# Expert tiles of a mixture-of-experts layer taken in pairs: 48-row down products in two row groups, rows turned one step earlier, down weights loaded in parts

## The chip, the cores and the metric

The kernel runs on one core of a Trainium2 chip. Its engines are named PE (TensorE; PEld is its weight load), DVE (VectorE), ACT (ScalarE), POOL (GpSimd) and SP (SyncE, which here only issues transfers). The metric is the device time of one launch in microseconds; lower is better. A step of an engine can wait for a semaphore that another engine, or a transfer that has landed, counts up.

## What is computed

One pre-norm transformer block in float32 on 4,096 tokens of width 256: linear attention with 16 heads first, then the mixture of experts below. The change touches the second part only. T is 4,096, E is 32 experts, M is 176, each token goes to 6 experts, and the shared expert is 352 wide.

```python
g = jnp.einsum('th,ehm->etm', xf, gate_w)
u = jnp.einsum('th,ehm->etm', xf, up_w)
eo = jnp.einsum('etm,emh->eth', jax.nn.silu(g) * u, down_w)
routed = jnp.einsum('te,eth->th', combine, eo)
shared = jax.nn.silu(xf @ sh_gate_w) * (xf @ sh_up_w) @ sh_down_w
return (routed + shared).reshape(b, s, h)
```

The kernel computes `eo` only for the 6 experts that a token has chosen.

## The kernel before

It has three stages. `phase_a` does the attention, the second norm and the routing, span by span of 256 tokens, and POOL scatters each token's row to six places of `rows_d`, an HBM table that is sorted by expert.

`phase_b` is the shared stage: PE runs the shared expert on 5 of its 8 blocks of 512 tokens (`gate_up` at L1365, `down` at L1379), while DVE finishes the routing and makes a table of tiles, and POOL scatters the last rows. A tile is 128 rows of one expert. ACT takes the sigmoid of each gate product (L1237) and also issues, between those sigmoids, the two loads of all down weights into `wd` (L1241): rows 0 to 87 and rows 88 to 175 of every expert, 88 partitions each. SP loads the first four tiles' rows (L1222). The stage ends when all engines have ended their lists.

`phase_c` is the expert loop, 28 rounds of 8 tiles, 224 in all, each round one body of a hardware loop, followed by the last three shared blocks and the final sum. The order of the work on each engine is the order in which it is written. For tile s PE does

- `gate_up(s)`: two products of 353 columns (gate, routing weight and up together), each 128 rows deep, L1680
- `turn_rows(s + 1)`: two transposes of the next tile's rows, L1668
- `turn_hidden(s - 1)`: two transposes of the hidden values of the tile before, L1700
- `down(s - 2)`: two products of 256 columns, each 88 rows deep, L1690

In the trace a float32 product shows as two passes, a transpose as one. ACT takes the sigmoid `sg` after `gate_up` (L1560) and copies both kinds of transposes out of PSUM (`xeT`, L1547; `hT`, L1553). DVE copies the token numbers (L1597), makes `hg` and `h` (L1598, L1601), and copies the output of tile s - 2 to `ye` (`taken`, L1586). POOL adds the 128 rows of `ye` to an accumulator in HBM with an indirect DMA (L1533). There are two accumulators, one for even tiles and one for odd, so before tile s POOL waits for the landing of tile s - 2, then for `ye` of tile s:

```python
apart(pool, added[(s - 2) % SLOTS], 16 * held(*off(r, s, -2)) + 16, passed)
apart(pool, ye_made[s % 2], use(r, s) + 1, passed)
```

`ye` has four buffers: DVE fills one only when the scatter of four tiles before has landed. SP loads the rows of tile s once `h` of tile s - 4 is made (L1480). Which expert a tile belongs to is read from the table by PE's own sequencer (`expert_of`, L1673), one tile ahead, and at the start of a round for two tiles of the round before as well.

## Time and profile before

| what | value |
|---|---|
| device time, 3 runs | 1119.69 us median (1117.71 to 1123.25) |
| device time of the profiled execution | 1119.73 us |
| its span, first to last instruction | 1117.6 us |
| expert loop, first to last `sg` | 482.7 to 1060.7 us |
| PE busy in the span | 1056.3 us (95%) |
| PE's granted clock, mean | 0.982 |
| DMA engines, 560 to 1065 us | 63% busy, 101 GB/s |

The 2.1 us between the device time and the span lie outside the profiled instructions and are taken as unchanged. The first 380 us or so are `phase_a`, the shared stage ends near 478 us, the expert loop fills the time to 1067 us, and the last 50 us are the late shared blocks and the final sum. PE's busy share alone does not tell what bounds a stage; the distances between starts do.

### The profile page before, as it was taken

To read this page: it belongs to the slowest core of one execution; us is meant where nothing else is said; L and a number is where in the kernel's file an instruction comes from. 1 tells how busy PE (TensorE), PEld (TensorE's weight loads), DVE (VectorE), ACT (ScalarE), POOL (GpSimd) and SP (SyncE) were. 2 spreads that over 40 slices of the span, in tenths; PEclk is the share of its full clock that TensorE was granted. 3 is DMA by queue.
4 is the path that set the end of the run, shared out by engine and by line. 5 is a ranking of instruction groups with operands and counts; after the bars stand their busy time and mean duration, and the time that the engine had idled before them with its cause. 6 is when DMAs were issued, how large, how long until landed. Compare 5 with 4: busy or idle time off the path is not lost.

```text
span 1117.6 us, 23763 instructions
## 1 busy us (share of the span) xinstructions
PE 1056.3 (95%) x6260; PEld 777.2 (70%) x6261; DVE 571.3 (51%) x1746; ACT 376.9 (34%) x1018; POOL 542.6 (49%) x448
## 2 busy tenths in 40 slices
PE   7999999999998769989999999999999999999998
PEld 7777777776775435557777777777777777777755
DVE  3557666666666443334444444444444444444445
ACT  3352544544533201123333333333333333333310
POOL 2000744745636276026665566665665656665610
PEclk9999999999999689989999999999999999999999
DMA  8131735736637288336666666666666666666678
GB/s 248 49 108 57 228 123 152 219 115 184 194 100 206 89 248 248 95 65 102 103 103 100 101 105 98 103 103 98 102 102 102 103 103 98 103 102 101 93 203 286
DMA packets 140182, 146.41 MB, mean 131 GB/s; under 512 B 13462, under 2 KB 131958, under 8 KB 140150
## 3 DMA queue, kind: packets, MB, share of 16 engines
q0 software_dynamic: 41472, 54.65, 29.7%
q1 hardware_dynamic: 91456, 84.44, 26.9%
q10 hardware_dynamic: 7222, 6.90, 2.2%
q8 instruction: 19, 0.31, 0.1%
q14 instruction: 13, 0.11, 0.0%
HBM read 69.93 MB, written 76.01 MB: 131 GB/s over the span
## 4 chain that ended last, share of the span: by engine, by line
PE 56%; issue 1%; ACT 0%; DVE 0%
PE pb L1680 24%; PE pb L1690 18%; PE pb L1668 4%; PE pb L1700 4%; PE pb L1719 3%; PE pb L1734 2%; ACT xeT L1547 0%; DVE wgu L1640 0%
## 5 line engine op out<-in xcount | busy, mean ns | idle before, releaser
L1533 POOL DMA_INDIRECT acc_d<-ye,token x224 | 349.2, 1559 | 277.8 <-DVE ye L1586 117.9
L1680 PE MATMUL pb<-wgu,xeT 128*128 x896 | 307.1, 464 | 2.0 <-ACT xeT L1547 1.9
L255 POOL DMA_INDIRECT rows_d<-xp,slots x192 | 186.3, 970 | 224.2 <-issue 154.6
L1690 PE MATMUL pb<-wd,hT 88*128 x896 | 234.5, 384 | 10.4 <-issue 10.2
L1680 PEld LDWEIGHTS pb<-wgu,xeT 128*128 128x128 f32 x896 | 171.7, 192 | 63.8 <-issue 4.6
L1560 ACT ACTIVATE sg<-pb 128x177 f32<-128x177 f32 x224 | 71.5, 319 | 387.5 <-PE pb L1680 387.5
L1690 PEld LDWEIGHTS pb<-wd,hT 88*128 88x128 f32 x896 | 152.1, 190 | 31.5 <-issue 18.6
L1597 DVE COPY token<-xp 128x1 uint32<-128x1 uint32 x224 | 34.4, 154 | 265.8 <-ACT sg L1560 255.7
L940 PE MATMUL pg<-xnT,wqk 128*128 128x256 f32 x512 | 118.0, 382 | 0.0
L1586 DVE COPY ye<-pb 128x256 f32<-128x256 f32 x224 | 95.1, 424 | 44.2 <-PE pb L1690 26.7
L940 PEld LDWEIGHTS pg<-xnT,wqk 128*128 128x128 f32 x512 | 95.0, 190 | 16.9 <-issue 5.2
L1668 PEld LDWEIGHTS pb<-ident,xp 128*128 128x128 f32 x448 | 62.9, 141 | 62.6 <-issue 38.7
L1601 DVE SCALAR_TENSOR_TENSOR h<-hg,sg,pb 128x176 f32<-128x176 f32 x224 | 89.1, 398 | 8.0
L760 DVE TENSOR_TENSOR sT<-pg,cmask 128x1024 f32<-128x1024 f32 x64 | 75.4, 1219 | 30.2 <-PE pg L975 27.8
L1547 ACT ACTIVATE xeT<-pb 128x256 f32<-128x256 f32 x224 | 85.8, 383 | 9.9 <-PE pb L1668 9.7
L1668 PE MATMUL pb<-ident,xp 128*128 128x128 f32 x448 | 85.8, 273 | 2.3 <-PEq L1406 2.3
L1700 PE MATMUL pb<-ident,h 128*88 128x128 f32 x448 | 85.9, 273 | 0.0
L1553 ACT ACTIVATE hT<-pb 88x256 f32<-88x256 f32 x224 | 83.2, 371 | 4.2 <-PE pb L1700 4.1
L1598 DVE TENSOR_TENSOR hg<-pb,sg 128x176 f32<-128x176 f32 x224 | 74.0, 331 | 0.0
L1700 PEld LDWEIGHTS pb<-ident,h 128*88 128x88 f32 x448 | 52.0, 123 | 0.8 <-issue 0.7
L575 ACT ACTIVATE a<-pg,rep 128x256 f32<-128x256 f32 x64 | 30.1, 470 | 61.9 <-PE pg L940 61.5
L975 PE MATMUL pg<-qz,kT 32*128 32x256 f32 x512 | 36.7, 400 | 6.0 <-DVE sT L760 6.0
(202 smaller groups left out, 1034.4 us busy)
## 6 DMA issues: line engine op xcount, KB each, us to landing
xp<-rows_d SPq DMA_DIRECT2D x224, 128.5 KB, 2.5
wgu<-acc_d SPq DMA_DIRECT2D x16, 512.0 KB, 8.1
wgu<-in_L_ffn_gate_w SPq DMA_DIRECT2D x16, 352.0 KB
wgu<-in_L_ffn_up_w SPq DMA_DIRECT2D x16, 352.0 KB
wd<-in_L_ffn_down_w ACTq DMA_DIRECT2D x2, 2816.0 KB
rows_d<-pad_row SPq DMA_DIRECT2D x8, 514.0 KB
xt<-in_L_attn_x SPq DMA_DIRECT2D x16, 256.0 KB, 3.5
xr<-in_L_attn_x SPq DMA_DIRECT2D x16, 256.0 KB, 4.1
```

The lines of the kernel that those rows point to most:

```text
L255: pool.indirect_dma_start(R["rows_d"][:, :], bass.IndirectOffsetOnAxis(ap=R["slots"][:, p, b * ST + t, k:k + 1], axis=0), R["xp"][p][b][:, ...
L760: nc.vector.tensor_tensor(sT[u % 2][:, f, :, :, :], pg[:, :, f * SPAN:(f + 1) * SPAN].rearrange("p r (a m) -> p r a m", m=P), bc(bc(cmask[ ...
L940: ins = nc.tensor.matmul(pg[:, bank(b, o), m * SPAN:(m + 1) * SPAN], wqk[:, 2 * (r // 2) + m, k, (r % 2) * P:(r % 2 + 1) * P], xnT[b][:, k ...
L1533: pool.indirect_dma_start(acc_d[s % 2][:, :], bass.IndirectOffsetOnAxis(ap=token[s][:], axis=0), ye[z][:], None, compute_op=ALU.add).then_ ...
L1547: nc.scalar.activation(xeT[p][:].rearrange("p k t -> p (k t)"), pb[:, p, 0:2 * P], ACT.Copy)\
L1553: nc.scalar.activation(hT[p][:].rearrange("p k t -> p (k t)"), pb[0:MH, 4 + p, 0:2 * P], ACT.Copy)\
L1586: nc.vector.tensor_copy(ye[z][:], pb[:, 6 + s % 2, 0:D]).then_inc(ye_made[s % 2], 1)
L1601: nc.vector.scalar_tensor_tensor(out=h[p][:], in0=hg[p][:], scalar=sg[p][:, M:M + 1], in1=pb[:, 2 + p, M + 1:WIDE], op0=ALU.mult, op1=ALU. ...
L1668: ins = nc.tensor.transpose(pb[:, p, k * P:(k + 1) * P], xe[z][:, k * P:(k + 1) * P], ident[:])
L1680: ins = nc.tensor.matmul(pb[:, 2 + p, 0:WIDE], xeT[p][:, k, :], wgu[:, bass.ds(e, 1), k, :].rearrange("p o c -> p (o c)"), start=(k == 0), ...
L1690: ins = nc.tensor.matmul(pb[:, 6 + p, 0:D], hT[p][:, k, :], wd[0:MH, bass.ds(e, 1), k, :].rearrange("p o d -> p (o d)"), start=(k == 0), s ...
L1700: ins = nc.tensor.transpose(pb[0:MH, 4 + p, k * P:(k + 1) * P], h[p][:, k * MH:(k + 1) * MH], ident[:])
```

## The change

It has three parts.

1. **Pairs and row groups.** The 176 hidden values of a tile are split into 128 and 48 instead of 88 and 88. The tile's `down_main` is one product 128 rows deep. The 48-row rests of an even tile and of the odd tile after it lie side by side in one DVE buffer `hp`, so that one transpose brings the first to partitions 0 to 47 and the second to 64 to 111; a pair so has three transposes instead of four. The two rest products (`down_rest`) are issued one after the other behind the odd tile's `down_main`. For the second one, the 48 down rows of that tile's expert must lie at partitions 64 to 111, so SP loads them from HBM once per odd tile (48 KB) behind the tile's rows, on the same semaphore. `h` of an odd tile is made in two pieces. DVE takes both outputs of a pair in the odd step.
2. **Order.** PE turns the next tile's rows ahead of `gate_up` instead of behind it, ACT copies them ahead of the sigmoid, and PE's sequencer reads the expert numbers ahead of `turn_hidden`. At the end of the loop the second late shared product comes ahead of the last pair's `down_main` and `down_rest`.
3. **Down weights in parts.** ACT issues the down weights in four parts of 8 experts, each as one transfer of 128 partitions and one of 48, behind the second sigmoid of each of the first four shared blocks.

```diff
+                if s % 2:
+                    e = sp.value_load(table_i[0:1, 2, s:s + 1], min_val=0, max_val=E - 1)
+                    sp.dma_start(rest[s // 2], down_w[bass.ds(e, 1), P:M, :].rearrange("o p d -> (o p) d"))\
+                      .then_inc(row_loaded[s], 16)
...
+            def load_down(c):
+                few = slice(c * (E // WD_PARTS), (c + 1) * (E // WD_PARTS))
+                act.dma_start(wd[:, few, 0, :], g["down_w"][few, 0:P, :].rearrange("e p d -> p e d"))\
+                   .then_inc(down_loaded, 16)
+                act.dma_start(wd[0:MR, few, 1, :], g["down_w"][few, P:M, :].rearrange("e p d -> p e d"))\
+                   .then_inc(down_loaded, 16)
...
-                    if (i, s) == (0, 0) and n < 2:
-
-                        act.wait_ge(xs_loaded[n], 16)
-                        act.dma_start(wd[0:MH, :, n, :], g["down_w"][:, n * MH:(n + 1) * MH, :].rearrange(
-                            "e p d -> p e d")).then_inc(down_loaded, 16)
-            act.wait_ge(down_loaded, 32)
+                    if n == 1 and 2 * i + s < WD_PARTS:
+                        load_down(2 * i + s)
+            act.wait_ge(down_loaded, 32 * WD_PARTS)
...
+                        for c0, c1, at in (((0, M, 0),), ((0, P, B_MAIN), (P, M, B_REST)))[p]:
+                            ins = nc.vector.scalar_tensor_tensor(
+                                out=hp[s // 2 % 2][:, at:at + c1 - c0], in0=hg[p][:, c0:c1], scalar=sg[p][:, M:M + 1],
+                                in1=pb[:, 2 + p, M + 1 + c0:M + 1 + c1], op0=ALU.mult, op1=ALU.mult)
+                        ins.then_inc(h_made[p], 1)
+                        if p == 1 and not (first and s < 2):
+                            taken(*off(r, s, -3))
                             taken(*off(r, s, -2))
...
+                def down_main(r, s, e):
                     p = s % 2
                     pe.wait_ge(hT_made[p], use(r, s) + 1)
                     pe.wait_ge(ye_made[p], use(r, s))
+                    nc.tensor.matmul(pb[:, 6 + p, 0:D], hT[p][:, 0:P],
+                                     wd[:, bass.ds(e, 1), 0, :].rearrange("p o d -> p (o d)"), start=True, stop=False)
+
+                def down_rest(s, e):
+
+                    nc.tensor.matmul(pb[:, 6, 0:D], hT[1][0:MR, P:2 * P],
+                                     wd[0:MR, bass.ds(e, 1), 1, :].rearrange("p o d -> p (o d)"),
+                                     start=False, stop=True).then_inc(ye_ready[0], 1)
+                    nc.tensor.matmul(pb[:, 7, 0:D], hT[1][HALF:HALF + MR, P:2 * P], rest[s // 2],
+                                     start=False, stop=True).then_inc(ye_ready[1], 1)
...
+                        if s >= UNROLL:
+                            late_gate_up(0, s - UNROLL)
+                        if not last or s < UNROLL - 1:
+                            turn_rows(*off(r, s, 1))
                         if s < UNROLL:
                             if s == 0:
                                 known[s] = expert_of(r, s)
                             gate_up(r, s, known[s])
-                        if not last or s < UNROLL - 1:
-                            turn_rows(*off(r, s, 1))
-                        if s <= UNROLL and not (first and s == 0):
-                            turn_hidden(*off(r, s, -1))
                         done = off(r, s, -2)
                         if s < 2 and not first:
                             known[s - 2] = expert_of(*done)
                         if s + 1 < UNROLL:
                             known[s + 1] = expert_of(r, s + 1)
+                        if s <= UNROLL and not (first and s == 0):
+                            turn_hidden(*off(r, s, -1))
                         if s - 2 in known:
-                            down(*done, known[s - 2])
+                            down_main(*done, known[s - 2])
+                            if s % 2:
+                                down_rest((s - 2) % UNROLL, known[s - 3])
```

PE's list in the middle of a round of the expert loop, one tile before the change (`pb` is the PSUM tensor, `xp` the tile's rows; ISA rows are register work):

```order
L1680 ISA
L1680 MATMUL pb<-wgu,xeT 128x353
L1680 ISA
L1680 MATMUL pb<-wgu,xeT 128x353
L1668 MATMUL pb<-ident,xp_1 128x128 x2
L1700 MATMUL pb<-ident,h 88x128 x2
L1673 TENSOR_LOAD table_i
L1673 ISA x2
L1690 ISA
L1690 MATMUL pb<-wd,hT 128x256
L1690 ISA
L1690 MATMUL pb<-wd,hT 128x256
```

PE's list at the same place after the change, here the odd step of a pair (L1694 is `turn_rows`, L1706 `gate_up`, L1732 `turn_hidden`, L1715 `down_main`, L1720 and L1723 `down_rest`); the even step ends at L1715 and has two transposes at L1732:

```order
L1694 MATMUL pb<-ident,xp_0 128x128 x2
L1706 ISA
L1706 MATMUL pb<-wgu,xeT 128x353
L1706 ISA
L1706 MATMUL pb<-wgu,xeT 128x353
L1699 TENSOR_LOAD table_i
L1699 ISA x2
L1732 MATMUL pb<-ident,hp 128x128
L1715 ISA
L1715 MATMUL pb<-wd,hT 128x256
L1720 ISA
L1720 MATMUL pb<-wd,hT 128x256
```

The transposes of the next rows moved from behind the gate and up products to the front; one of the four transposes and one of the four full-height down products of a pair are gone, and the two 48-row products stand together at its end.

ACT's list in the shared stage before the change, around the loads of the down weights:

```order
L1237 ACTIVATE sig<-pb 128x512
L1241 DMA wd<-in_L_ffn_down_w 88x32x256
L1237 ACTIVATE sig<-pb 128x512
L1241 DMA wd<-in_L_ffn_down_w 88x32x256
L1237 ACTIVATE sig<-pb 96x512
L1237 ACTIVATE sig<-pb 128x512 x2
```

And after it, the first two of the four parts:

```order
L1252 ACTIVATE sig<-pb 128x512 x2
L1242 DMA wd<-in_L_ffn_down_w 128x8x256
L1244 DMA wd<-in_L_ffn_down_w 48x8x256
L1252 ACTIVATE sig<-pb 96x512
L1252 ACTIVATE sig<-pb 128x512 x2
L1242 DMA wd<-in_L_ffn_down_w 128x8x256
```

Between the second and the third sigmoid ACT now issues a quarter of the weights, where it issued the second half of them.

## Rows read from the trace of the kernel before

**Rows 1.** The page: groups (count, busy us, mean ns, idle before), and one transfer's issues.

```profile
L1680 PE MATMUL pb<-wgu,xeT 128*128 x896 | 307.1, 464 | 2.0 <-ACT xeT L1547 1.9
...
L1601 DVE SCALAR_TENSOR_TENSOR h<-hg,sg,pb 128x176 f32<-128x176 f32 x224 | 89.1, 398 | 8.0
...
L1598 DVE TENSOR_TENSOR hg<-pb,sg 128x176 f32<-128x176 f32 x224 | 74.0, 331 | 0.0
...
xp<-rows_d SPq DMA_DIRECT2D x224, 128.5 KB, 2.5
```

**Rows 2.** Stages: length, busy us by engine, granted PE clock, DMA share, GB/s.

```profile
398.00:407.00 9.00, 0.64 (x2) 0.00 (x0) 1.15 (x2) 1.08 (x2) 6.87 (x8) 0.65 0.87 269
407.00:415.00 8.00, 7.71 (x26) 6.29 (x27) 5.42 (x23) 0.00 (x0) 6.09 (x7) 0.76 0.82 242
```

**Rows 3.** The chain that ended last, one steady tile and a round's wrap: start, us, what.

```profile
810.84 1.19 PE pb L1680 x4
812.03 0.22 PE pb L1668 x2
812.25 0.22 PE pb L1700 x2
812.46 0.87 PE pb L1690 x4
813.33 1.19 PE pb L1680 x4
...
814.96 0.22 issue
815.18 1.12 PE pb L1690 x4
816.30 1.19 PE pb L1680 x4
```

**Rows 4.** The line of the sigmoid: count, durations, first and last start.

```profile
L1560 ACT ACTIVATE sg<-pb x224: 319/319/320, 482.7 to 1060.7; 128x177 f32<-128x177 f32 x112
```

**Rows 5.** The scatter's line, 560 to 1065 us: what it waited for, time to landing.

```profile
L1533 POOL DMA_INDIRECT acc_d<-ye,token x196: 1556/1560/1575, 559.9 to 1063.0; - x196
...
  DMA acc_d<-ye,token: 95.8, 76
  DVE ye L1586: 60.1, 50
...
DMA to landing us min/median/max: 3.7/4.1/4.6
```

**Rows 6.** POOL in time: start, us, operation, idle before and its releaser.

```profile
785.51 1.56 POOL L1533 DMA_INDIRECT acc_d<-ye,token  x1 [1.98 <-issue]
787.37 1.56 POOL L1533 DMA_INDIRECT acc_d<-ye,token  x1 [0.30 <-issue]
790.14 1.56 POOL L1533 DMA_INDIRECT acc_d<-ye,token  x1 [1.21 <-DMA acc_d<-ye,token]
```

**Rows 7.** PE in `phase_a`: start, us, operation; L975 is four 32-row groups.

```profile
204.69 1.04 PE L916 MATMUL pg<-ident,xp 128*128 128x128 f32 x8
205.56 1.89 PE L959 MATMUL po<-wvT,xnT 128*128 128x256 f32 x8
...
215.14 0.71 PE L1008 MATMUL pkv<-vz,ktok 128*128 128x128 f32 x4
215.78 1.15 PE L975 MATMUL pg<-qz,kT 32*128 32x256 f32 x16
216.86 0.49 PE L990 MATMUL po<-qT,kvm 128*128 128x128 f32 x2
```

**Rows 8.** ACT in the shared stage.

```profile
388.03 0.57 ACTq L1241 DMA_DIRECT2D wd<-in_L_ffn_down_w  x1
391.37 0.60 ACT L1237 ACTIVATE sig<-pb 128x512 f32<-128x512 f32 x1 [2.77 <-PE pb L1365]
391.38 13.67 ACTq L1241 DMA_DIRECT2D wd<-in_L_ffn_down_w  x1
405.10 1.08 ACT L1237 ACTIVATE sig<-pb 96x512 f32<-96x512 f32 x2 [13.13 <-issue]
```

**Rows 9.** PE in the shared stage, and the end of DVE's routing work.

```profile
396.76 1.88 PE L1365 MATMUL pb<-xs,shu 128*128 128x512 f32 x4
396.82 0.24 DVE L225 TENSOR_TENSOR next_row<-pb,next_row 128x32 f32<-128x32 f32 x1
...
407.29 7.22 PE L1379 MATMUL pb<-shd,hs 128*128 128x256 f32 x24 [8.65 <-DVE hs L1322]
414.35 1.88 PE L1365 MATMUL pb<-xs,shg 128*128 128x512 f32 x4
...
456.07 5.36 PE L1379 MATMUL pb<-shd,hs 128*128 128x256 f32 x24
461.27 1.88 PE L1365 MATMUL pb<-xs,shg 128*128 128x512 f32 x4
```

**Rows 10.** POOL and SP at the end of the shared stage, PE's first expert step.

```profile
443.26 0.97 POOL L255 DMA_INDIRECT rows_d<-xp,slots  x1 [0.30 <-issue]
...
448.83 3.91 SPq L1222 DMA_DIRECT2D xp<-rows_d  x4
...
477.24 0.38 SPq L1206 DMA_DIRECT2D acc_d<-ys  x1
...
478.21 0.41 PE L1668 MATMUL pb<-ident,xp 128*128 128x128 f32 x2 [2.32 <-PEq L1406]
```

**Rows 11.** The tail in time: last `ye`, first sums, last late product.

```profile
1066.31 0.42 DVE L1586 COPY ye<-pb 128x256 f32<-128x256 f32 x1 [4.08 <-PE pb L1690]
1073.51 2.06 SPq L1493 DMA_DIRECT2D wgu<-acc_d  x4
1098.51 1.23 DVE L1627 TENSOR_TENSOR wgu<-wgu 128x1024 f32<-128x1024 f32 x1 [2.36 <-DMA wgu<-acc_d]
1107.16 7.11 PE L1734 MATMUL pb<-shd,wgu 128*128 128x256 f32 x24 [2.17 <-issue]
```

More of the change, by code:

```diff
@@ L1155, in phase_b @@
         xe = [g["route"]["xp"][0][s // ST][:, s % ST, :] for s in range(SLOTS)]
+        rest = [wd[HALF:HALF + MR, n, 1, :] for n in range(UNROLL // 2)]
+        down_w = g["down_w"]
         ys = t1("ys", [P, 4, D])
@@ L1410, in phase_b, with phase_c @@
         stored = [sum(1 for i, s in EARLY if s == side) for side in range(2)]
-        phase_c(nc, sb, sem, sems, g, wd, table_i, xe, row_loaded, pb, sh_stored, stored, late)
-def phase_c(nc, sb, sem, sems, g, wd, table_i, xe, row_loaded, pb, sh_stored, stored, late):
+        phase_c(nc, sb, sem, sems, g, wd, rest, table_i, xe, row_loaded, pb, sh_stored, stored, late)
+def phase_c(nc, sb, sem, sems, g, wd, rest, table_i, xe, row_loaded, pb, sh_stored, stored, late):
     rows_d, acc_d, ident, wgu, shg, shu, shd, x2nT_d = (
@@ L1428, in phase_c @@
         hg = ring("hg", 2, [P, M])
-        h = ring("h", 2, [P, M])
-        hT = ring("hT", 2, [MH, 2, P])
+        B_REST, B_MAIN = M + HALF - MR, M + HALF
+        hp = ring("hp", 2, [P, B_MAIN + P])
+        hT = [sb("hT0", [P, P], F32, own), sb("hT1", [P, 2 * P], F32, own)]
         ye = ring("ye", SLOTS, [P, D])
@@ L1558, in one_round @@
                         p = s % 2
+                        if not (last and s == UNROLL - 1):
+                            turned_in(*off(r, s, 1))
                         act.wait_ge(gu_ready[p], use(r, s) + 1)
                         nc.scalar.activation(sg[p][:], pb[:, 2 + p, 0:M + 1], ACT.Sigmoid).then_inc(sg_made[p], 1)
-                        if not (last and s == UNROLL - 1):
-                            turned_in(*off(r, s, 1))
                         if not (first and s == 0):
@@ L1592, in one_round @@
                         z = s % SLOTS
[L1593 removed]
+                        dve.wait_ge(row_loaded[z], loads(s) * (held(r, s) + 1))
                         if not first:
@@ L1600, in one_round @@
                         dve.wait_ge(hg_made[p], use(r, s) + 1)
-                        nc.vector.scalar_tensor_tensor(out=h[p][:], in0=hg[p][:], scalar=sg[p][:, M:M + 1],
-                                                       in1=pb[:, 2 + p, M + 1:WIDE], op0=ALU.mult, op1=ALU.mult)\
-                          .then_inc(h_made[p], 1)
-                        if not (first and s < 2):
+                        for c0, c1, at in (((0, M, 0),), ((0, P, B_MAIN), (P, M, B_REST)))[p]:
[5 more added lines that the diff above has]
+                            taken(*off(r, s, -3))
                             taken(*off(r, s, -2))
+                for pair in range(2):
+                    nc.vector.memset(hp[pair][:, M:B_REST], 0.0)
                 one_round(0, True)
@@ L1683, in gate_up @@
                     ins.then_inc(gu_ready[p], 1)
-                def down(r, s, e):
+                def down_main(r, s, e):
                     p = s % 2
@@ L1688, in down @@
                     pe.wait_ge(ye_made[p], use(r, s))
-                    for k in range(2):
-                        ins = nc.tensor.matmul(pb[:, 6 + p, 0:D], hT[p][:, k, :],
-                                               wd[0:MH, bass.ds(e, 1), k, :].rearrange("p o d -> p (o d)"),
-                                               start=(k == 0), stop=(k == 1))
-                    ins.then_inc(ye_ready[p], 1)
+                    nc.tensor.matmul(pb[:, 6 + p, 0:D], hT[p][:, 0:P],
[6 more added lines that the diff above has]
+                                     start=False, stop=True).then_inc(ye_ready[1], 1)
                 def turn_hidden(r, s):
@@ L1698, in turn_hidden @@
                     pe.wait_ge(hT_made[p], use(r, s))
-                    for k in range(2):
-                        ins = nc.tensor.transpose(pb[0:MH, 4 + p, k * P:(k + 1) * P],
-                                                  h[p][:, k * MH:(k + 1) * MH], ident[:])
+                    pair = hp[s // 2 % 2]
+                    for k, at in enumerate(((0,), (B_MAIN, P))[p]):
+                        ins = nc.tensor.transpose(pb[:, 4 + p, k * P:(k + 1) * P], pair[:, at:at + P], ident[:])
                     ins.then_inc(h_turned[p], 1)
```

20 lines of the change are left out of this document (12 added, 8 removed).

## The prediction

> **What bounds the kernel now.** I read the expert loop first, because it is half of the time. The sigmoid of a tile stands 224 times between 482.7 and 1060.7 us [rows 4], so a tile takes 578.0 / 223 = 2.59 us and a round of eight 20.7 us. The chain of work shows what such a tile is made of [rows 3]: 1.19 us for the four passes of the gate and up products, 0.22 us for each pair of transposes, 0.87 us for the four passes of the down products. That is 2.49 us from one `gate_up` to the next, with no gap, so a pair of tiles takes 4.98 us and four pairs 19.9 us. The remaining 0.8 us of a round sit at its wrap, where PE waits for its own sequencer: in the chain the step after the wrap lasts 2.97 us (813.33 to 816.30) instead of 2.49 [rows 3]. The same place shows "issue", no other engine.
>
> A second chain is almost as long, and PE's busy share does not show it. POOL may start the scatter of tile s only when that of tile s - 2 has landed. From start to landing it takes 3.7 to 4.6 us, 4.1 in the median [rows 5]. The two fastest starts of this kind are 4.63 us apart (785.51 to 790.14) [rows 6], which against the shortest landing of 3.7 us leaves 0.93 us from a landing to the next start. With the median landing, two tiles cannot take less than 4.1 + 0.93 = 5.03 us, a round 20.1 us. POOL starts were released by a landing 76 times and by `ye` 50 times in 505 us [rows 5]: PE at 20.7 us and the scatter chain at 20.1 us are 3% apart.
>
> Then the shared stage. PE stands still for 8.65 us ahead of the first shared down product at 407.29, waiting for DVE, which waits for a sigmoid [rows 9]. ACT could not take that sigmoid: it was held for 13.67 us in the issue of the second half of the down weights, while the first half had taken 0.57 us [rows 8]. In the still stretch the granted clock falls (0.65, then 0.76 [rows 2], so part of the time at the lower of the two levels), and the down product that follows takes 7.06 us to the next start, where the same product later takes 5.20 [rows 9].
>
> **The change, part by part.**
>
> *Down weights in parts.* What is issued at a time falls from 32 x 88 = 2,816 rows to 8 x (128 + 48) = 1,408. The first issue of 2,816 rows took 0.57 us with nothing ahead of it [rows 8], so half of that should pass as easily, and the next part comes only one shared block later, some 15 us, more than the 13.67 us in which the old queue made room. The third sigmoid then comes one product of 3.4 us behind the one at 391.37 [rows 8], at about 395; DVE ends its routing at 397.06 [rows 9], makes the hidden values by 398.6, and PE ends its product at 396.76 + 1.88 = 398.64 and goes on. Gain: 8.65 us, and 7.06 - 5.20 = 1.86 us if the clock does not fall, less 0.1: **10.4 us**. What could be late next: the first four tiles' rows are issued at 448.83 for 3.91 us, once POOL's scatters have landed, the last of which starts at 443.26 and is not moved; two rests add about half as much again, so they end near 455. The stage now ends with SP's last store at 477.24 and would end at 467 [rows 10]. Still covered, so the 10.4 us reach the expert loop.
>
> *Three transposes and six passes instead of four and eight.* A pass of 256 columns costs 0.215 us (0.87 / 4), a transpose 0.11 [rows 3]. If both 48-row products run abreast, a pair saves two passes and one transpose: 0.43 + 0.11 = 0.54 us. Do they run abreast? `phase_a` has products in four 32-row groups: 16 passes of 256 columns from 215.78 to 216.86, 1.08 us, where eight passes of full height take 1.9 [rows 7]. Four at a time are 4 x 0.215 = 0.86 us. So row groups do overlap, in float32, with both passes.
>
> *What the row groups cost.* The four passes ahead of them (L1008, 128 columns each) start at 215.14, and the full-height product behind them at 216.86: 1.72 us for 4 x 0.108 + 0.86 = 1.29 us of passes (the 0.108 is (205.56 - 204.69) / 8) [rows 7]. 0.43 us are left for going into the row groups and out again. The change does that once per pair: in behind `down_main`, out ahead of the next transposes. I take 0.43, from 32-row groups, the nearest rows; the bounds are nothing and twice that. So a pair goes from 4.98 to 4.98 - 0.54 + 0.43 = 4.87 us. The Trainium skill, "TensorEngine Tiling (Array Packing)", has a table under Theoretical Speedup that gives up to 2x for a contraction of at most 64 rows, and says under Key Properties that switching the mode drains the engine. By the table alone a pair would take 4.44 us; the rows put the switches at four fifths of the gain, and I go by them.
>
> *The order.* `gate_up` waited 2.0 us in all for its turned rows [rows 1], so turning them earlier wins nothing by itself. It covers something: `turn_hidden` now comes straight behind `gate_up`, and `h` of the tile before must be ready there. From the end of `gate_up(s - 1)` to `turn_hidden(s - 1)` PE has 0.22 + 0.43 + 0.22 + 1.19 = 2.06 us in the shortest case; the sigmoid (0.32 [rows 4]), `hg` (0.33) and `h` (0.40) [rows 1] with the copy and the hand-overs between them need about 1.5. The rows of tile s + 1 are wanted 1.19 us earlier, some 4.7 us after their issue, and take 2.5 [rows 1]; the rest behind them adds about 1. Covered. On SP a second issue of about 1.1 us per pair stands in a list that has 4.9. On DVE the extra piece of `h` adds some 0.15 us to 0.40 [rows 1] in the odd tile; DVE is half idle. The reads of expert numbers lose cover at the wrap (they stood behind 1.6 us of queued work, now behind 1.19, two reads being about 1.5): 0 to 0.3 us per round.
>
> *The loop.* PE's round becomes 4 x 4.87 + 0.8 = 20.3 us, up to 20.6 with the wrap. The scatter chain stays at 20.1, plus what the new transfers add: 48 KB to 513 KB per pair on engines that are 63% busy; 0.1 us on every landing would make it 20.5. Two bounds so close do not hide in each other; I take 20.4. Against 20.7 that is 0.3 x 28 = **8.4 us**.
>
> *The tail.* The last pair's outputs now come behind the second late shared product and both together. `ye` of tile 222 stood at 1066.31 and the sums were fetched at 1073.51, after the last landing [rows 11]. With 3.4 us of late product ahead, and the scatters of the pair behind one another, the fetch starts about 3.8 us later. The sum that DVE adds at 1098.51, waiting for its transfer, then comes as much later and stands in the way of the hidden values for the last late down product, for which PE waits 2.17 us already [rows 11]. DVE has about 2.5 us of room there, so **+1 us**.
>
> Sum: 1119.7 - 10.4 - 8.4 + 1 = **1102 us**. The profiled execution, 1119.73 us, lies on the median of the runs, 1119.69, so no correction is due.
>
> **Rivals.**
>
> 1. *The expert loop gains nothing.* Landings slower by 0.1 to 0.15 us, or the full 0.3 at the wrap, put the round at 20.6 to 20.7. For it: the scatter chain is 3% from the bound. Against: nothing in these rows shows a landing over 4.6 us [rows 5], at a DMA share that rises by less than a tenth. Time: 1119.7 - 10.4 + 1 = 1110.
> 2. *Both limits give way.* Switches cost nothing and the landings come at their shortest, 3.7: PE 4 x 4.44 + 0.8 = 18.6, scatter 4 x 4.63 = 18.5. Then 2.1 x 28 = 59 us, time 1052. Switches alone at nothing only reach the scatter chain: 20.1, time 1093.
> 3. *The 48-row products do not overlap* (slower). The passes of one product keep the second one waiting, or the accumulation onto two banks does. Then a pair is 4.87 + 0.43 = 5.30, a round 22.0, + 36 us: 1119.7 - 10.4 + 36 + 1 = 1146. It decides from a pair of 5.2 us on, where the loop's loss (0.13 x 112 = 15 us) exceeds the shared stage's gain by over 0.5%. Against it: the 32-row groups do overlap [rows 7]. For it: those do not accumulate.
> 4. *The parts hold ACT as before*, so the change does not do there what it says: 1112. Against: 0.57 us for twice as many rows [rows 8].
>
> **How the numbers follow.** Forecast (1096 to 1107) 0.6; loop gains nothing 0.13; beyond the scatter chain's present bound, by rival 2 in part or whole, 0.12; no overlap or dearer switches 0.09; parts hold ACT 0.06. The range leaves out the no-overlap case and most of rival 2: 1090 to 1114. This measurement can tell about 0.5% from no change, 5.6 us. Faster by more than that (under 1114.1): 0.6 + 0.12 + most of 0.13 and of 0.06, held down a little for what I have not seen: 0.84. Within: 0.06. Slower: 0.1.
>
> **What would show each step.** Shared stage: ACT's issues all under 1 us, no wait of PE ahead of the first L1379 product, clock full there, first expert step near 468 us. Pair: in the chain, two rests in about 0.43 us of passes and 0.2 us on either side, 4.87 us between even `gate_up`s. Loop: more of POOL's starts released by landings than by `ye`, the median landing still 4.1, and PE sometimes waiting for `ye` ahead of `down_main`. Tail: the first sums fetched some 3.8 us later against PE's late products, and a longer wait ahead of the last L1734 product. I am wrong if the four rest passes take 0.86 us, if ACT is still held, or if landings move by more than 0.1 us.

## The result, and the profile after

| what | before | after |
|---|---|---|
| device time, median of 7 runs | 1117.65 us (1115.07 to 1123.25) | 1111.38 us (1108.74 to 1112.19) |
| profiled execution, its span | 1119.73, 1117.6 us | 1109.98, 1108.2 us |
| expert loop, first to last `sg` | 482.7 to 1060.7 us | 472.4 to 1047.2 us |

The ratio is 0.9936 [0.9917, 0.9955], so the change saves about 7 us where I forecast 17.6. The base of that forecast, 1119.7 us, was the median of three runs, 2 us above the median of seven. The time lies inside the range, just beyond the 1110 us of the first rival. Ratios are taken over executions at the usual granted clock, so run 3 below is without one of 1231.38 us at a clock of 0.844. The two profiled executions lie 9.75 us apart, more than the medians, since that of before was 2 us above its median and that of after 1.4 us below.

**Where the time went.** The first sigmoid of the shared stage starts at 386.5 us instead of 388.0, 1.5 us that the change has no part in. From there to the first expert step the stage is 8.8 us shorter, the loop from first to last `sg` 3.2 us, and from the last `sg` to the end it takes 4.1 us longer (61.0 instead of 56.9). -1.5 - 8.8 - 3.2 + 4.1 = -9.4, which is the difference of the spans.

**The shared stage.** ACT in after, against [rows 8]. The issues of the down weights take 0.38 to 1.03 us, and the sigmoid that came at 405.10 stands at 393.26:

```profile
389.84 0.38 ACTq L1242 DMA_DIRECT2D wd<-in_L_ffn_down_w  x1
...
393.26 0.59 ACT L1252 ACTIVATE sig<-pb 96x512 f32<-96x512 f32 x1 [2.84 <-PE pb L1377]
...
406.38 1.03 ACTq L1244 DMA_DIRECT2D wd<-in_L_ffn_down_w  x1
```

PE in after, against [rows 9] and the first expert step of [rows 10]:

```profile
397.02 5.46 PE L1391 MATMUL pb<-shd,hs 128*128 128x256 f32 x24
...
458.40 7.14 PE L1391 MATMUL pb<-shd,hs 128*128 128x256 f32 x24 [2.13 <-DVE hs L1334]
...
467.87 0.63 PE L1694 MATMUL pb<-ident,xp 128*128 128x128 f32 x4 [2.33 <-PEq L1418]
```

There is no wait ahead of the first down product, and it takes 5.46 us instead of 7.22. But the last down product of the stage now takes 7.14, where it took 5.46 before, behind a wait as long:

```profile
470.43 5.46 PE L1379 MATMUL pb<-shd,hs 128*128 128x256 f32 x24 [2.12 <-DVE hs L1322]
```

The stretches of after show why (columns as in [rows 2]): the clock is at its full level where it was at 0.65 before, and dips at the stage's end, behind a wait of 2.13 us. The third row is the start of the loop:

```profile
395.00:404.00 9.00, 9.00 (x33) 5.98 (x32) 7.20 (x26) 0.60 (x1) 6.86 (x8) 1.00 0.93 268
456.00:470.00 14.00, 8.33 (x30) 6.32 (x30) 2.77 (x6) 1.25 (x3) 0.00 (x0) 0.87 0.48 157
470.00:480.00 10.00, 10.00 (x39) 6.14 (x39) 4.11 (x16) 3.43 (x11) 0.00 (x0) 0.84 0.18 45
```

The start of the loop in before had less clock, 0.57:

```profile
478.00:490.00 12.00, 9.78 (x24) 5.60 (x25) 1.60 (x6) 2.33 (x7) 0.00 (x0) 0.57 0.21 66
```

So the dip that the idle PE had behind it at 398 to 415 is gone, one at the stage's end has come, and the one at the loop's start is smaller. The loop's first round takes 18.1 us instead of 22.1, and most of these 4 us are clock: the rows above lose 12.00 x (1 - 0.57) = 5.2 us of full speed before and 10.00 x (1 - 0.84) = 1.6 after, an estimate. The last round is 1.3 us shorter. The 26 rounds between take 20.76 us in the mean against 20.69, so together 2 us more.

**These dips come and go.** In seven of the twelve runs below (5 to 10 and 12) the clock stays full at the stage's end behind the same wait, here in run 6:

```profile
460.10 5.46 PE L1391 MATMUL pb<-shd,hs 128*128 128x256 f32 x24 [2.12 <-DVE hs L1334]
```

At the loop's start, over 470 to 480 us, it lies between 0.54 and 0.85 in the runs that reach the loop as early, though little differs between them up to there. So what the two profiled executions gain or lose by clock need not be the change's.

**The steady pair.** The chain of after, a pair and a wrap behind it, as in [rows 3]:

```profile
774.16 1.19 PE pb L1706 x4
775.36 0.22 PE pb L1732 x2
775.57 0.43 PE pb L1715 x2
776.01 0.22 PE pb L1694 x2
776.23 1.19 PE pb L1706 x4
777.42 0.11 PE pb L1732
777.53 0.43 PE pb L1715 x2
777.96 0.41 PE pb L1720
...
778.59 0.37 PE pb L1694 x2
778.96 0.63 issue
779.59 1.45 PE pb L1706 x4
781.04 0.73 issue
```

The even step takes 776.23 - 774.16 = 2.07 us and the odd one 778.96 - 776.23 = 2.73, 4.80 for the pair, where I had worked out 4.87. PE's list in time shows the rests abreast: each product at L1723 starts 0.01 us behind its partner at L1720, here the first of two passes, then the second of L1720 and the transposes behind:

```profile
777.89 0.48 PE L1720 MATMUL pb<-wd,hT 48*128 x1
777.90 0.48 PE L1723 MATMUL pb<-wd,hT 48*128 48x256 f32 x1
778.21 0.38 PE L1720 MATMUL pb<-wd,hT 48*128 x1
...
778.52 0.44 PE L1694 MATMUL pb<-ident,xp 128*128 128x128 f32 x2
```

**The wrap.** Four pairs of 4.80 make 19.2 us, and the round takes 20.7. So the wrap costs 1.5 us where it cost 0.8. The usual wrap has "issue" behind the first two `gate_up`s of the round, and slower steps behind these gaps:

```profile
737.94 1.20 PE pb L1706 x4
739.14 0.48 issue
739.62 0.43 PE pb L1732 x2
...
741.96 0.20 issue
```

The wrap at 778.96 above is the dearest of the 27, in a round of 21.6 us. It also has 0.63 us of "issue" ahead of `gate_up`; one other wrap has such a gap of 0.60, three have 0.10 to 0.17, the rest less.

**The scatter chain.** The scatter's line in after, 560 to 1050 us, against [rows 5]: the landing fell from 4.1 to 3.8 us in the median, and POOL waits for `ye` three times as often as for landings (70 to 23):

```profile
  DVE ye L1607: 111.6, 70
  DMA acc_d<-ye,token: 47.1, 23
...
DMA to landing us min/median/max: 3.7/3.8/4.5
```

### The profile page after: what moved, and what is told of

Its sections match the earlier page's. It is cut to its first block, busy times and chain, and to the rows that moved or that the text cites. A ratio compares the mean times of both kernels' runs of the same rounds, so it can differ in the third digit from the quotient of the medians.

```text
span 1108.2 us, 24433 instructions
## 1 busy us (share of the span) xinstructions
PE 1043.2 (94%) x6148; PEld 691.9 (62%) x6149; DVE 570.4 (51%) x1860; ACT 395.5 (36%) x1018; POOL 543.3 (49%) x448
## 4 chain that ended last, share of the span: by engine, by line
PE 55%; issue 2%; DVE 0%; ACT 0%
PE pb L1706 25%; PE pb L1715 9%; PE pb L1720 6%; PE pb L1694 6%; PE pb L1732 4%; PE pb L1750 3%; PE pb L1765 2%; PE pb L1723 0%; DVE wgu L1648 0%; DVE wgu L1666 0%; DVE wgu L1645 0%; DVE ye L1607 0%; ACT xeT L1568 0%
## 5 line engine op out<-in xcount | busy, mean ns | idle before, releaser
L1706 PE MATMUL pb<-wgu,xeT 128*128 x896 | 306.8, 465 | 2.8 <-issue 2.6
L1706 PEld LDWEIGHTS pb<-wgu,xeT 128*128 128x128 f32 x896 | 153.9, 192 | 53.7 <-issue 5.1
L1715 PE MATMUL pb<-wd,hT 128*128 x448 | 138.1, 390 | 0.0
L1623 DVE SCALAR_TENSOR_TENSOR hp<-hg,sg,pb 128x176 f32<-128x176 f32 x336 | 103.1, 335 | 8.0
L1732 PEld LDWEIGHTS pb<-ident,hp 128*128 128x128 f32 x336 | 44.7, 140 | 81.0 <-issue 62.3
L1694 PE MATMUL pb<-ident,xp 128*128 128x128 f32 x448 | 91.8, 287 | 2.3 <-PEq L1418 2.3
L1732 PE MATMUL pb<-ident,hp 128*128 128x128 f32 x336 | 75.2, 278 | 19.5 <-issue 18.1
L1607 DVE COPY ye<-pb 128x256 f32<-128x256 f32 x224 | 84.2, 417 | 18.0 <-PE pb L1720 18.0
L1694 PEld LDWEIGHTS pb<-ident,xp 128*128 128x128 f32 x448 | 54.3, 141 | 51.0 <-issue 39.3
L1574 ACT ACTIVATE hT<-pb 128x128 f32<-128x128 f32 x224 | 73.6, 329 | 26.5 <-PE pb L1732 25.0
L1715 PEld LDWEIGHTS pb<-wd,hT 128*128 128x128 f32 x448 | 67.3, 190 | 17.6 <-issue 13.6
L1723 PE MATMUL pb<-wd,hT 48*128 48x256 f32 x224 | 78.0, 428 | 0.0
L1720 PE MATMUL pb<-wd,hT 48*128 x224 | 78.0, 428 | 0.0
```

The lines of the kernel that those rows point to most:

```text
L1607: nc.vector.tensor_copy(ye[z][:], pb[:, 6 + s % 2, 0:D]).then_inc(ye_made[s % 2], 1)
L1623: ins = nc.vector.scalar_tensor_tensor(out=hp[s // 2 % 2][:, at:at + c1 - c0], in0=hg[p][:, c0:c1], scalar=sg[p][:, M:M + 1], in1=pb[:, 2 ...
L1694: ins = nc.tensor.transpose(pb[:, p, k * P:(k + 1) * P], xe[z][:, k * P:(k + 1) * P], ident[:])
L1706: ins = nc.tensor.matmul(pb[:, 2 + p, 0:WIDE], xeT[p][:, k, :], wgu[:, bass.ds(e, 1), k, :].rearrange("p o c -> p (o c)"), start=(k == 0), ...
L1715: nc.tensor.matmul(pb[:, 6 + p, 0:D], hT[p][:, 0:P], wd[:, bass.ds(e, 1), 0, :].rearrange("p o d -> p (o d)"), start=True, stop=False)
L1720: nc.tensor.matmul(pb[:, 6, 0:D], hT[1][0:MR, P:2 * P], wd[0:MR, bass.ds(e, 1), 1, :].rearrange("p o d -> p (o d)"), start=False, stop=Tru ...
```

## The experiments

Each run is compared with the kernel before, timed beside it on the same chip; its median was 1117.77 us for the first four, 1117.49 for the second four and 1117.69 for the last. Two of my readings of the wrap were to be told apart. **L**, landing: the rest's transfer counts on the same semaphore as the tile's rows, so PE's `turn_rows(1)`, ahead of `gate_up(0)`, waits for the second transfer of tile 1, and everything behind it in PE's sequencer is held, the read of the expert number too. **R**, reads: in the first steps of a round two reads of expert numbers stand behind 1.19 us of queued `gate_up` alone.

**1. Parts alone** (the kernel before, each part two transfers of 88 partitions).

```diff
-                    if (i, s) == (0, 0) and n < 2:
+                    if n == 1 and 2 * i + s < 4:
+                        few = slice(8 * (2 * i + s), 8 * (2 * i + s) + 8)
+                        for k in range(2):
+                            act.dma_start(wd[0:MH, few, k, :], ...)
...
+            act.wait_ge(down_loaded, 128)
```

> The kernel before with the down weights in four parts of 8 experts (still two halves of 88 rows), nothing else changed. Theory A (the parts carry the whole gain, pairs and order give nothing net): the third sigmoid and the first shared down product come some 9 us earlier, PE does not stand still ahead of it, expert rounds stay at 20.65 us, time 8 to 11 us under the kernel before, that is at or slightly below the changed kernel. Rival (the parts give less because the lower clock only moves to another place, and the pairs give the rest): 3 to 6 us under before.

Measured: 1107.25 us, ratio 0.991 [0.9891, 0.9929]. The loop lasts 575.1 us with rounds of 20.6, a median landing of 4.1 us and a wrap of 0.7. So the parts are worth 10 us by themselves, the size of my first term. By the ratios pairs and order, as made, cost about 3 us on top; the intervals overlap, so what is shown is that they gain nothing. The traces agree: the loops are equally long (575.1 and 574.8), and the tail from the last `sg` to the end is 56.9 us here, 61.0 in the changed kernel.

**2. The rest on a semaphore of its own** (the changed kernel; PE waits for the rest ahead of the rest products).

```diff
-                              .then_inc(row_loaded[z], 16)
+                              .then_inc(rest_loaded[s // 2], 16)
...
                 def down_rest(r, s, e):
+                    pe.wait_ge(rest_loaded[s // 2], 16 * r + 16)
```

> The changed kernel, but the 48 down rows of the odd tile count on semaphores of their own, which PE awaits ahead of the rest products alone, not ahead of turning the rows. Theory L (the stall at a round's wrap comes from the rest's landing, for which PE's sequencer waits at the first step of a round): the gap of PE's sequencer behind the branch (0.2 to 1.0 us) goes, the wrap costs 0.3 to 0.6 us less per round, 8 to 16 us under the changed kernel. Theory R (it comes from the table reads, which stand behind less queued work): the sequencer's gap shrinks but the reads still end late, less than 3 us gained.

Measured: 1099.95 us, 0.9844 [0.9823, 0.9865], 10 us less than the changed kernel by the ratios; in the profile the loop is 7.1 us shorter (567.7), rounds 20.47 in the mean. In its chain at a wrap `gate_up` follows the turned rows without a gap (777.60), and the gaps behind the first two `gate_up`s stay:

```profile
778.79 0.44 issue
779.23 0.43 PE pb L1734 x2
...
781.57 0.28 issue
```

L holds for about 0.3 us per round (20.76 to 20.47) and is not all of it.

**3. Reads behind `turn_hidden` again** (the changed kernel).

```diff
+                        if s <= UNROLL and not (first and s == 0):
+                            turn_hidden(*off(r, s, -1))
                         done = off(r, s, -2)
...
                             known[s + 1] = expert_of(r, s + 1)
-                        if s <= UNROLL and not (first and s == 0):
-                            turn_hidden(*off(r, s, -1))
```

> The changed kernel with the reads of the expert numbers behind turning the hidden values again, as before the change. Theory R (the wrap stalls since the reads have only the gate and up products as cover): 0.3 to 0.7 us less per round, 8 to 18 us under the changed kernel. Theory L (late landing): no gain; it can even lose, since a read now stands between the hidden values and the down products in each step.

Measured: 1127.96 us, 1.0086 [1.0065, 1.0107]; the loop lasts 593.8 us, rounds 21.37 in the mean. The first two steps of a round last as long as in the changed kernel (2.83 and 3.29 us against 2.88 and 3.32); the gap there has only moved behind the turned hidden values. And two odd steps of each round are new losers, 3.06 and 3.25 us instead of 2.74. In the dearer one, between the turned hidden values and `down_main`:

```profile
785.03 0.23 issue
785.26 0.69 PE pb L1715 x2
```

One read costs nothing behind 1.19 us of queued work and 0.3 to 0.5 us in these steps, behind a wait for `h`. So the reads' early place is worth 17 us (1.0086 against 0.9936 of 1118 us), and where I had taken it for a loss at the wrap alone, it is a condition of the short steps. It does not say that R is wrong: it moves the reads to a worse place, not out of the wrap.

**4. The tail in its old order** (the changed kernel, one late product ahead of the last pair instead of two).

```diff
-                        if s >= UNROLL:
-                            late_gate_up(0, s - UNROLL)
+                        if s == UNROLL:
+                            late_gate_up(0, 0)
...
+                late_gate_up(0, 1)
                 late_gate_up(0, 2)
```

> The changed kernel with the second late shared product behind the last pair's down products again. Theory: DVE's list has the last two outputs ahead of the first late hidden values, so the late product in front of them holds PE for 2.2 us and drops its clock; with the old order that wait and the slow stretch go, 3 to 5 us under the changed kernel. Rival (the last scatters and sums bound the tail, as I had argued for 1 us): 0 to 1 us.

Measured: 1107.96 us, 0.991 [0.9892, 0.9928], 3 us less than with the new order, with intervals that just overlap; the traces carry it. From the last `sg` to the end it takes 57.5 us (after: 61.0). PE in the changed kernel waits behind the last rests, and runs its next two products at less clock:

```profile
1059.25 2.67 PE L1750 MATMUL pb<-xs,shg 128*96 128x512 f32 x4 [2.17 <-DVE wgu L1648]
1061.71 2.91 PE L1750 MATMUL pb<-xs,shu 128*96 128x512 f32 x4
1064.46 1.88 PE L1750 MATMUL pb<-xs,shg 128*128 128x512 f32 x4
```

It waits for DVE, which had the hidden values of the first late block queued behind the two `ye` of the last pair, and these waited 7.97 us for PE:

```profile
1057.12 0.76 DVE L1607 COPY ye<-pb 128x256 f32<-128x256 f32 x2 [7.97 <-PE pb L1720]
...
1058.50 0.69 DVE L1648 TENSOR_TENSOR wgu<-pb,wgu 128x512 f32<-128x512 f32 x1
```

With the old order the same products follow without a wait, 1.88 us each:

```profile
1057.73 1.88 PE L1750 MATMUL pb<-xs,shu 128*128 128x512 f32 x4
1059.44 1.88 PE L1750 MATMUL pb<-xs,shg 128*96 128x512 f32 x4
```

The wait comes with the new order in every run that has it, the lower clock does not. In run 9 the product behind it runs at full clock, and the tail is 59.3 us:

```profile
1042.34 1.96 PE L1750 MATMUL pb<-xs,shg 128*96 128x512 f32 x4 [2.17 <-DVE wgu L1648]
```

So of the changed kernel's 61.0 us the order is 1.8 (59.3 against 57.5) and the dip 1.7.

**5. Whole down weights** (the changed kernel; two transfers of all experts, 128 and 48 partitions).

```diff
-                    if n == 1 and 2 * i + s < WD_PARTS:
-                        load_down(2 * i + s)
+                    if (i, s) == (0, 0) and n < 2:
+                        at, rows = ((0, P), (P, MR))[n]
+                        act.dma_start(wd[0:rows, :, n, :], ...)
```

> The changed kernel with the down weights in two whole transfers again (128 partitions and 48, all 32 experts), issued behind the first two sigmoids. Theory (ACT is held in the issue of the second transfer until the first has drained): ACT is held again for some 10 us, PE stands still ahead of the first shared down product, time 8 to 11 us over the changed kernel. Rival (what held ACT were 88-partition transfers of equal size; a smaller second transfer of 48 rows passes): within 3 us of the changed kernel.

Measured: 1114.67 us, 0.9973 [0.9952, 0.9994]. ACT is held for 11.61 us by the second issue and PE waits 6.58 us:

```profile
391.01 11.61 ACTq L1256 DMA_DIRECT2D wd<-in_L_ffn_down_w  x1
```

```profile
404.85 7.82 PE L1394 MATMUL pb<-shd,hs 128*128 128x256 f32 x24 [6.58 <-DVE hs L1337]
```

The mechanism is back, a little smaller than in [rows 8, 9]. The time is 4 us over the changed kernel by the ratios, whose intervals overlap a little, and 8 by the spans of the two profiled executions (1116.4 and 1108.2), against 10 in run 1; the executions of this kernel range from 1112.8 to 1118.8, so how much of the parts' gain is clock that comes and goes I leave open.

**6. Rows turned behind `gate_up`** (the changed kernel; PE and ACT in the old order, the reads kept ahead of `turn_hidden`).

```diff
-                        if not last or s < UNROLL - 1:
-                            turn_rows(*off(r, s, 1))
...
                             gate_up(r, s, known[s])
+                        if not last or s < UNROLL - 1:
+                            turn_rows(*off(r, s, 1))
```

> The changed kernel with the next tile's rows turned behind the gate and up products again, on PE and ACT; the reads stay ahead of turning the hidden values, now behind 0.22 us more of queued work. Theory L (PE's sequencer waits at the wrap for the landing of the rest, since turning the rows stands first): as good as the own semaphore or nearly, 5 to 10 us under the changed kernel. Theory S (turning ahead is needed, since without it the gate products wait for ACT's copy of the rows, or the sigmoid for that copy): slower than the changed kernel by 3 us or more.

Measured: 1118.49 us, 1.001 [0.9991, 1.003]; loop 586.5 us, even steps 2.23, odd steps 2.78. ACT and PE in time, in this kernel:

```profile
784.25 0.38 ACT L1568 ACTIVATE xeT<-pb 128x256 f32<-128x256 f32 x1
```

```profile
784.78 1.45 PE L1706 MATMUL pb<-wgu,xeT 128*128 x4
```

The copy of the turned rows ends at 784.63, and the `gate_up` that needs it starts 0.15 us later. Its first pass takes 0.56 us, the other three 0.46. Before the change four passes of `down` lay between, 0.43 us more; the pairs took these away in the even step. In the chain such a `gate_up` takes 1.36 us instead of 1.19, and this is the 0.17 us by which the even step is longer. A pair in this place takes 5.01 us, and two tiles took 4.98 before: the pairs gain nothing without the new order. Per round the old place costs 4 x 0.21 = 0.84 us in the pairs and takes 0.6 off the wrap, presumably since less stands there ahead of the first `gate_up`; the rounds are 0.27 us longer in the mean (21.03). The rest of the loop's 11.7 us is mostly its first round, 22.2 us at a clock of 0.54 over 470 to 480.

**7. Own semaphore, and the reads spread** (run 2, and at the wrap the read of the next tile's expert moved from behind `gate_up` of the first two steps to just ahead of the next `gate_up`, so that one read stands behind each `gate_up`, not two).

```diff
-                            if s == 0:
+                            if s not in known:
                                 known[s] = expert_of(r, s)
...
                             known[s - 2] = expert_of(*done)
-                        if s + 1 < UNROLL:
+                        elif s + 1 < UNROLL:
                             known[s + 1] = expert_of(r, s + 1)
```

> The kernel with the own semaphore for the rests, and in the first two steps of a round the next expert's read moved from behind this step's gate products to just ahead of the next ones, so that no step has two reads in a row. Theory R (what is left of the wrap's cost, 1.1 us per round, are reads with too little queued work ahead): 0.4 to 0.9 us less per round, 10 to 25 us under the own-semaphore kernel, near 1085. Rival (the scatter chain takes over as soon as PE is faster, since two tiles cannot be under 3.83 + 0.93 = 4.8 us): at most 4 us gained.

Measured: 1083.74 us, 0.9689 [0.9665, 0.9713]; loop 549.5 us, rounds of 19.79 in the mean. The chain at a wrap:

```profile
789.53 0.15 issue
789.69 1.45 PE pb L1708 x4
```

Against run 2 this is 17 us by the ratios and 18.2 in the loop. So R holds, and it is the larger of the two (17 us against L's 10). With PE faster, POOL now waits for landings more than for `ye`, as I had expected of the changed kernel.

**8. The same with the old tail** (runs 7 and 4 together; the diffs are theirs).

> The kernel with the own semaphore and the spread reads, and the old order at the end of the expert loop. The tail's 3 to 4 us come on top: 3 to 5 us under the kernel without the old tail order.

Measured: 1081.78 us, 0.9678 [0.9652, 0.9705]. The tail's order is worth 3 us on the changed kernel and at most 2 here; the intervals of runs 7 and 8 overlap, so by themselves they do not show a difference. In the profiled executions the tails are alike (57.6 and 57.5 us), since in that of run 7 the clock stays full behind the wait and at the last down product.

**9. The reads spread, alone** (the changed kernel with the diff of run 7, the rest on the old semaphore).

> The changed kernel with the spread reads alone; the rests still count on the rows' semaphore. If the reads are the larger part of the wrap's cost: 10 to 18 us under the changed kernel, near 1096. If the late landing at the first step takes over what the reads give free (both stall the same sequencer at the same place): under 6 us gained.

Measured: 1091.98 us, 0.9775 [0.9745, 0.9805]; loop 558.4 us. The reads alone: 18 us against the changed kernel. The semaphore on top: 0.9775 to 0.9689, 10 us, the same as without the spread reads (run 2). The two costs of the wrap add.

**10. Parts and spread reads, without pairs** (run 1 with the diff of run 7).

> The kernel before with the down weights in parts and the spread reads: no pairs, no row groups, old order. It had 0.8 us of stall per wrap. Theory: the reads are 0.4 to 0.6 us of it, so a round goes from 20.6 to 20.1, 8 to 14 us under the kernel with the parts alone, if the scatter chain (4.1 + 0.93 us per two tiles, 20.1 a round) lets it; the difference to the kernel with own semaphore and spread reads is then what pairs, row groups and order are worth: 10 to 15 us.

Measured: 1095.8 us, 0.9807 [0.9778, 0.9836]; loop 566.8 us, rounds of 20.28 in the mean. The crowded reads were a cost of the kernel before too, 11.5 us against run 1, about two thirds of what they cost in the changed one. Here POOL waits for landings 77 times and for `ye` 42 times over 560 to 1040 us, and the two limits all but meet: PE's four pairs of 4.98 are 19.9 us, the scatter chain with 4.0 us of landing 4 x 4.93 = 19.7.

Against this kernel, pairs and order with the wrap repaired (run 7) give 13 us by the ratios and 17.3 in the loop, 3.4 of them in the first round, where the clock was lower here (0.54 against 0.85 over 470 to 480).

**11. Run 7 with the rows turned behind `gate_up`** (the diffs of runs 2, 6 and 7).

> The kernel with own semaphore and spread reads, but with the next tile's rows turned behind the gate and up products. Theory S (turning ahead is worth something by itself: the transposes stand where PE is going back to full height, and ACT's and PE's lists meet less): an even step 2.23 instead of 2.06 us and an odd one 2.78 instead of 2.74, 0.8 us per round, 15 to 25 us slower. Rival (those steps were longer only because of the reads): within 4 us.

Measured: 1100.76 us, 0.9855 [0.9825, 0.9884], 17 us more than run 7 by the medians (18.6 by the ratios); loop 564.5 us, steps of 2.23 and 2.78. A pass of `gate_up` (mean ns behind the second comma) takes 485 ns here, over 560 to 1020 us:

```profile
L1708 PE MATMUL pb<-wgu,xeT 128*128 x729 | 265.0, 485 | 2.4 <-issue 1.9
```

In run 7 it takes 464:

```profile
L1708 PE MATMUL pb<-wgu,xeT 128*128 x747 | 255.9, 464 | 5.6 <-issue 5.2
```

The means hide what happens: about one pass in four, the first of a `gate_up`, takes 0.56 us, the others 0.46 as before, and no idle time of PE shows it. Half of these long passes are those of the even steps, which use the late copy and make the step 0.17 us longer. The others stand behind the rests, where run 7 has the transposes, and add 0.04. Per round that is 0.84 us again. The wrap gives back 0.4 of it (20.23 - 4 x 5.01 = 0.2, in run 7 19.79 - 19.20 = 0.6), so the rounds differ by 0.44 us, 12 us in all; 2.5 us more are the first round, at a clock of 0.66 instead of 0.85.

**12. Sixteen tiles per round** (run 8 with a body of 16 tiles, so 14 wraps instead of 28; four rest buffers as before).

```diff
-UNROLL = 8
+UNROLL = 16
```

> Own semaphore, spread reads, old tail order, and rounds of 16 tiles, so 14 wraps instead of 28. Theory R (what is left, 0.5 us per wrap, is the wrap itself): 14 x 0.5 = 7 us less, if the scatter chain at (3.9 + 0.93) us per two tiles lets PE through, 1075 to 1078. Rival (the scatter chain binds at 19.3 to 19.7 us per eight tiles): within 2 us of the kernel with rounds of 8.

Measured: 1073.58 us, 0.9624 [0.9587, 0.9661], the fastest kernel of the study, 3.8% under the kernel before and 6 us under run 8 by the ratios, near the 7 that I had expected. The loop lasts 541.5 us. Eight tiles without a wrap among them take 19.2 us and those with one 19.6 to 19.9, but for the first with 20.8, so a repaired wrap costs 0.4 to 0.7 us. POOL's starts over 560 to 1020 us were released by a landing 81 times and by `ye` 7 times:

```profile
  DMA acc_d<-ye,token: 88.3, 81
...
  DVE ye L1609: 8.4, 7
...
DMA to landing us min/median/max: 3.6/3.9/5.8
```

By the prediction's formula the scatter chain needs 4 x (3.9 + 0.93) = 19.3 us for eight tiles, PE's pairs 4 x 4.80 = 19.2, and 19.2 were measured. The two limits meet here, and no run tells which of them holds.

## Why the prediction was wrong

**Shared stage, -10.4: right in kind, -8.8 measured here.** ACT is free (one of its eight issues took 1.03 us, where I had written under 1), PE does not wait ahead of the first down product, the clock is full there, and the first expert step stands at 467.87 where I wrote "near 468". The 1.6 us that are missing against the sum are the 1.7 us of the dip at the stage's end (7.14 instead of 5.46), one of those that come and go: PE had the same wait there before, at full clock. By run 1 the parts are worth 10 us in the time.

**Pair, 4.87 us: 4.80.** The rests run abreast: 0.62 us (777.96 to 778.59) for four passes that are 0.86 in a row and 0.43 at full overlap, so 0.19 us more. The transposes behind them take 0.37 us instead of 0.22, 0.15 more. Together 0.34, where I took 0.43 from the 32-row products of the first stage. The Trainium skill, "TensorEngine Tiling (Array Packing)", Key Properties, says that a change of tiling mode drains the engine; the trace agrees in that the extra time stands around the rests. It does not show that all of it is the two changes: the second pass, where no mode changes, also starts 0.32 us behind the first (777.89 to 778.21), and a full-height pass takes 0.22. Rival 3 is out.

**Order, reads: the step that failed.** I wrote that the reads "lose cover at the wrap", "0 to 0.3 us per round", and that the earlier wanted rows with their rest behind them were "covered". The wrap went from 0.8 to 1.5 us, which is 0.7 x 28 = 20 us and ate the pairs' 0.18 x 112 = 20 us. Two things were wrong.

- I counted from the issue of the rows, 4.7 us ahead, for all tiles. At a wrap SP itself stands behind its own branch and reads. In the trace of after, at the dearest wrap, SP issues the rows of tile 1 at 774.51 and its rest at 775.72, and PE's wait for both is over at 778.40, 2.7 us after the second issue. PE's sequencer had its branch behind it at 777.43, so it stood 1.0 us at this wait, in front of the read of the first expert number (778.63). At the other wraps it is 0.06 to 0.76 us, 0.2 in the median. Run 2 takes this away: 0.3 us per round, 10 us in the time.
- I set two reads of about 0.75 us against 1.19 and forgot that the sequencer starts even: it must have `turn_rows` and the first read behind it before `gate_up` is queued at all. At the same wrap it reads at 779.87 and 780.66, and `turn_hidden` starts only at 781.77, 0.73 us after PE ran dry. The next step, with two reads as well, loses 0.19 more. The usual wrap loses 0.48 and 0.20 at these two places. Runs 7 and 9 take this away: 17 to 18 us, of which run 10 shows 11.5 to have been there before.

**"Turning them earlier wins nothing by itself": wrong.** I read the cover of the turned rows in the kernel before, where `gate_up` waited 2.0 us in all [rows 1]. The change removes part of that cover itself. Runs 6 and 11 give the price of the old place: 8 us as the change was made, 17 to 19 with the wrap repaired.

**Scatter chain, "stays at 20.1": not at first.** The landings came 0.3 us sooner, so 3.8 + 0.93 = 4.73 us for two tiles, 18.9 for a round, and it did not bind at 20.7. As a limit it was read rightly, but it lies lower than I put it: it comes level with PE only when PE's wraps are repaired (runs 10 and 12). Why landings take 3.8 us with pairs and 4.1 without was not tried; with pairs two `ye` are made together and POOL's starts come in twos, but that is a guess.

**Loop, -8.4: -3.2, and that mostly from the clock.** The first round gained 4 us, about 3.6 of them by the smaller dip, the last 1.3, and the 26 between lost 2. Rival 1, "the expert loop gains nothing", is what happened, by more than "the full 0.3 at the wrap" and without slower landings.

**Tail, +1: +4.1.** I did name the longer chain over the sums, 40 us later, but the wait came at once: behind the last pair, where DVE's list has both `ye` ahead of the first late hidden values. It is 2.17 us of waiting and 5.21 us instead of 3.43 for two products at less clock (1059.25 to 1064.46). By runs 4 and 9 the order is 1.8 us of the 4.1 and the dip 1.7; the other 0.6 is there with the old order too (57.5 against 56.9). The chain that I had named does not bind: the sums are fetched 4.2 us later against the last `sg` (17.0 us behind it instead of 12.8), near my 3.8, but PE waits 2.17 us ahead of the last down product, as before.

## What to carry to other kernels

When steps get shorter, price again everything that was hidden behind them, at the round's wrap above all: the sequencer's reads, its waits, and the copies on the way to the next product, each against the queued work that is left and not against what covered it before. A second transfer on a semaphore that something early waits for moves that wait, so give it its own and await it where its data are used. And an edit's price depends on the others: turning rows ahead had little to gain on the old steps (2.0 us of waiting in all, not tried by itself), was worth 8 us on the paired ones and 17 with the wrap repaired. Last, look at more than one wrap or dip before pricing it: the wrap whose chain is shown first is the dearest of 27, and a dip of the clock in one kernel's execution was missing in another's.

## What the hardware showed beyond that

- A late operand does not always show as idle time. In run 6 the first pass of a `gate_up` in the even step takes 0.56 us instead of 0.46, and the step is 0.17 us longer, with no idle time ahead of it in the trace.
- A read of a number by PE's sequencer, with its register work, takes about 0.8 us (779.87 to 780.66 from one to the next). Two of them behind one `gate_up` at the start of a round left PE without work, one did not.
- The granted clock fell at places where PE had waited about 2 us, but not each time: behind 2.13 us ahead of the product at 458.40 (0.87 over 456 to 470) and 2.17 us ahead of the one at 1059.25, and not behind the same waits in runs 6 (460.10) and 9 (1042.34).
- The issue of a large transfer by ACT took 0.38 to 1.03 us with a quarter of the weights, and 11.61 us as the second of two whole ones, where the first had 4,096 rows (128 x 32).
